# Key-weight product moved between the tables and the second gather; weight loads, block numbers and tile one-hots rearranged

### What is the reference?

```python
x = x + gnn(layernorm(x), src, dst, edge_type)      # x: 625 x 512, 10000 edges, 8 relations
x = x + ffn(layernorm(x))

def gnn(input, heads, tails, rel):
    h_self = input @ W_self.T + b_self
    H_all = einsum('rod,nd->rno', W_rel, input) + b_rel      # 16 tables of 625 x 512
    agg = segment_sum(H_all[rel, tails], heads) + segment_sum(H_all[rel + R, heads], tails)
    return relu(h_self + agg)

def ffn(x):                                          # G, H, DQK, DV, L = 8, 16, 128, 128, 100
    xn = l2norm(x) * gamma
    q = xn @ Wq + bq;  k, v = split(xn @ Wkv + bkv)
    w = silu(k @ aw1 + aw1_b) @ aw2 + aw2_b          # 100 landmarks
    w = (softmax(w, -1) / s + softmax(w, -2) / L) / 2
    kc, vc = einsum(k, w), einsum(v, w)
    z = softmax(q . kc / sqrt(128)) . vc             # per group and head
    h1 = silu(l2norm(z) * g1 @ w1 + b1)
    return silu(l2norm(h1) * g2 @ w2 + b2)
```

### What does the change do?

- `keys_weights` runs after the last table and before the second gather; ScalarE and VectorE split its result before their first tile of that gather.
- `wkt` lies where `wq_raw0` and `w1_raw` are and is loaded in one transfer during table 4. The four loads of `wkv` and the first loads of `wq_raw0` and `w1_raw` are issued when eight tiles of the second gather are left.
- Block numbers are read into registers by eights in both gathers.
- `tile_hot` and VectorE's operation that makes it are gone. GpSimd makes `tile_val` from `tile_no`, `tile_of` and `vals` in ten operations of 84 elements per group, and waits for `tile_of` alone.
- The self product takes blocks 2, 3, 4 ahead of the wait for `unpacked`, then blocks 0 and 1.

```diff
@@ -97,8 +97,11 @@
     ones = whole.put("ones", [128, 128])
     ones_r = whole.put("ones_r", [1, RB], F32R)
     colc = whole.put("colc", [128, C_END])
+    raw_at = whole.at
     wq_raw0 = whole.put("wq_raw0", [128, HU, D])
     w1_raw = whole.put("w1_raw", [128, HU, FH])
+    wkt = Shelf(raw_at).put("wkt", [128, G, D])
+    assert whole.at - raw_at == 4 * G * D
     kf = whole.put("kf", [128, G, L])
     vc_h = whole.put("vc_h", [L, G, DK], F32R)
     vc_l = whole.put("vc_l", [L, G, DK], F32R)
@@ -137,7 +140,6 @@
     wr_l = graph.put("wr_l", [128, 2, KB, D], F32R)
     late = Shelf(wr_at)
     wkv = late.put("wkv", [128, KB, 2 * G * DK])
-    wkt = late.put("wkt", [128, G, D])
     assert late.at <= graph.at
 
     msg_at = graph.at
@@ -173,7 +175,6 @@
     base_m = early.put("base_m", [EP, 2, NB])
     tb = [early.put(f"tb{i}", [1, MC]) for i in range(2)]
     lane_hot = early.put("lane_hot", [EP, SK, SB, MP], F32R)
-    tile_hot = early.put("tile_hot", [EP, SK, SB, MC])
     tile_val = early.put("tile_val", [EP, SK, SB, 2, MC], F32R)
     sorted_i = early.put("sorted_i", [MP, MC], I32)
     rel_i = early.put("rel_i", [MP, MC], I32)
@@ -249,7 +250,7 @@
     S = {n: sem(n) for n in (
         "edges_in", "cols_in", "consts", "pad_zero", "dve", "ln_var", "ln_sd", "rows_ready", "rows_t", "xn_hi",
         "xn_lo", "xg_ready", "wr_hi", "wr_lo", "table_mm", "hout_ready", "edge_cols", "blocks_ready",
-        "val_step", "vals_ready", "cs_mm", "cs_ready", "rank_mm", "hots_ready", "vals_hot", "sort_mm", "unpacked",
+        "val_step", "vals_ready", "cs_mm", "cs_ready", "rank_mm", "pos_ready", "hots_ready", "vals_hot", "sort_mm", "unpacked",
         "bself_in", "bself_hi", "bself_lo", "hot_ready", "msg_hi", "msg_lo", "seg_mm", "agg_mm", "x1_ready", "x1_saved",
         "lm_in", "kv_in", "a1_mm", "a1_hi", "a1_lo", "c1_ready", "hid_mm", "hid_ready", "wt_mm", "wt_ready",
         "wt2_max", "wt2_exp", "wt2_ready", "wt_t", "w_sh", "w_exp", "w_ready", "lm_mm", "lm_ev", "ct_ready",
@@ -282,7 +283,7 @@
 
     SORT_AT = [2 * NB + 1 + q * (6 * NB - 1) // SQ for q in range(SQ)]
     TILES_AT = [8 * NB + 1 + t // 2 if t < 2 * (8 * NB - 1) else 2 * R * NB - 1 for t in range(MD)]
-    KEYS_AT = MD + MD // 2
+    RL = 8
 
     def over_units(eng, step):
 
@@ -356,10 +357,8 @@
                     .then_inc(h_saved[j % 2][b], 16)
             if j + 2 < R2:
                 load_brel(j + 2, j % 2)
-            if j == 3:
-                sp.dma_start(wq_raw0[:, :, :].rearrange("p h d -> p (h d)"), wq_t[0]).then_inc(wq_in[0], 16)
-            if j == 5:
-                sp.dma_start(w1_raw[:, :, :].rearrange("p h d -> p (h d)"), wz_w1[0, 0]).then_inc(S["w1_in"], 16)
+            if j == 4:
+                sp.dma_start(wkt[:, :, :], wk_t).then_inc(S["lm_in"], 16)
             if j == 6:
                 sp.dma_start(a1w[:, :, :], aw1).then_inc(S["lm_in"], 16)
                 sp.dma_start(a2w[:, :], aw2).then_inc(S["lm_in"], 16)
@@ -367,12 +366,12 @@
                 sp.dma_start(rowc[:, 1:2], aw2_b).then_inc(S["lm_in"], 16)
 
         sp.wait_ge(S["table_mm"], NB * (R2 + 1))
-        for g in range(G):
-            sp.wait_ge(S["seg_mm"], MD + 2 * (g + 1))
-            sp.dma_start(wkt[:, g, :], wk_t[:, g, :]).then_inc(S["lm_in"], 16)
+        sp.wait_ge(S["a1_mm"], 1)
+        sp.wait_ge(S["seg_mm"], 2 * MD - MR)
         for kb in range(KB):
-            sp.wait_ge(S["seg_mm"], MD + 2 * G + 8 * (kb + 1))
             sp.dma_start(wkv[:, kb, :], w_kv[:, kb, :]).then_inc(S["kv_in"], 16)
+        sp.dma_start(wq_raw0[:, :, :].rearrange("p h d -> p (h d)"), wq_t[0]).then_inc(wq_in[0], 16)
+        sp.dma_start(w1_raw[:, :, :].rearrange("p h d -> p (h d)"), wz_w1[0, 0]).then_inc(S["w1_in"], 16)
 
         sp.wait_ge(S["agg_mm"], NB)
         sp.dma_start(bvb[:, :], b_v.to_broadcast([L, G * DK])).then_inc(S["kv_in"], 16)
@@ -493,13 +492,16 @@
         pool.wait_ge(S["vals_ready"], 3)
         for q in range(SQ):
             k = q % SK
-            pool.wait_ge(S["hots_ready"], 2 * (q + 1))
+            if q == 0:
+                pool.wait_ge(S["pos_ready"], 1)
             if q >= SK:
                 pool.wait_ge(S["sort_mm"], q + 1 - SK)
-            pool.tensor_tensor(tile_val[:, k, :, :, :],
-                               tile_hot[:, k, :, :].unsqueeze(2).to_broadcast([EP, SB, 2, MC]),
-                               vals[:, q * SB:(q + 1) * SB, :].unsqueeze(3).to_broadcast([EP, SB, 2, MC]),
-                               ALU.mult).then_inc(S["vals_hot"], 1)
+            for c in range(SB):
+                for a in range(2):
+                    e = q * SB + c
+                    ins = pool.tensor_scalar(tile_val[:, k, c, a, :], tile_no[:, :], tile_of[:, e:e + 1],
+                                             vals[:, e, a:a + 1], ALU.is_equal, ALU.mult)
+            ins.then_inc(S["vals_hot"], 1)
 
 
         pool.wait_ge(S["unpacked"], 2)
@@ -633,10 +635,9 @@
             for t in range(MD):
                 if i > SELF and TILES_AT[t] // NB == table_no(i):
                     split_msg(t)
+        hi_a1()
         for t in range(MD, 2 * MD):
             split_msg(t)
-            if t == KEYS_AT + MR:
-                hi_a1()
 
 
         act.wait_ge(S["ln_var"], 2)
@@ -823,9 +824,6 @@
 
                 dve.wait_ge(S["sort_mm"], q + 1 - SK)
             part = slice(q * SB, (q + 1) * SB)
-            dve.tensor_tensor(tile_hot[:, k, :, :], spread(tile_of[:, part], [EP, SB, MC]),
-                              tile_no[:, :].unsqueeze(1).to_broadcast([EP, SB, MC]), ALU.is_equal)\
-                .then_inc(S["hots_ready"], 1)
             dve.tensor_tensor(lane_hot[:, k, :, :], spread(lane_of[:, part], [EP, SB, MP]),
                               lane_no[:, :].unsqueeze(1).to_broadcast([EP, SB, MP]), ALU.is_equal)\
                 .then_inc(S["hots_ready"], 1)
@@ -889,6 +887,7 @@
         link(dve.tensor_copy(tile_of[:, :], pos_tile[:, :]))
         link(dve.scalar_tensor_tensor(out=lane_of[:, :], in0=tile_of[:, :], scalar=-float(MP), in1=pos[:, :],
                                       op0=ALU.mult, op1=ALU.add))
+        dve.nop().then_inc(S["pos_ready"], 1)
         split_wr(2)
         for n in range(NB + 1, 2 * NB):
             drain(n)
@@ -915,10 +914,9 @@
             lo(a1_l[:, :, :], ps[:, 7, 0:KB * L].rearrange("p (k l) -> p k l", k=KB), a1_h[:, :, :], "a1_lo")
             dve.tensor_tensor(c1[:, :], ps[0:L, 6, 0:1], rowc[:, 0:1], ALU.add).then_inc(S["c1_ready"], 1)
 
+        lo_a1()
         for t in range(MD, 2 * MD):
             split_msg(t)
-            if t == KEYS_AT + MR:
-                lo_a1()
 
 
         for b in range(NB):
@@ -1216,6 +1214,7 @@
         def sort(q):
 
             d, s, k = q // SN, q % SN, q % SK
+            pe.wait_ge(S["hots_ready"], q + 1)
             pe.wait_ge(S["vals_hot"], q + 1)
             for c in range(SB):
                 mm = pe.matmul(ps[:, d, 0:2 * MC], lane_hot[:, k, c, :],
@@ -1244,15 +1243,18 @@
             pe.matmul(dst, hot[:, k, 0:RB], msg_h[:, k, :], start=False, stop=False)
             pe.matmul(dst, hot[:, k, 0:RB], msg_l[:, k, :], start=False, stop=False).then_inc(S["seg_mm"], 1)
 
+        block_regs = {}
+
         def segments(ts):
-            if ts:
-                blocks = tile_blocks(ts[0] // MD, ts[0] % MD, len(ts))
-                for t, block_of in zip(ts, blocks):
-                    segment(t, block_of)
+            for t in ts:
+                d, n = t // MD, t % MD
+                if n % RL == 0:
+                    block_regs[d] = tile_blocks(d, n, min(RL, MD - n))
+                segment(t, block_regs[d][n % RL])
 
         def keys_weights():
 
-            pe.wait_ge(S["lm_in"], 16 * (4 + G))
+            pe.wait_ge(S["lm_in"], 16 * 5)
             pe.wait_ge(S["cols_in"], 16)
             pe.wait_ge(S["hout_ready"], NB * R2)
             for kb in range(KB):
@@ -1269,8 +1271,9 @@
             pe.wait_ge(S["wr_lo"], i + 1)
             if i == SELF:
 
-                pe.wait_ge(S["unpacked"], 2)
-                for b in range(NB):
+                for b in (2, 3, 4, 0, 1):
+                    if b == 0:
+                        pe.wait_ge(S["unpacked"], 2)
                     block_mm(i, b, ps[0:RB, b, :], False).then_inc(S["table_mm"], 1)
                 pe.wait_ge(S["bself_lo"], 1)
                 for b in range(NB):
@@ -1294,10 +1297,8 @@
                 ts = [t for t in range(MD) if TILES_AT[t] == n]
                 segments(ts)
 
-        for n in range(0, MD, MR):
-            segments([MD + m for m in range(n, min(n + MR, MD))])
-            if n <= KEYS_AT - MD < n + MR:
-                keys_weights()
+        keys_weights()
+        segments(range(MD, 2 * MD))
 
         for b in range(NB):
             pe.matmul(ps[0:RB, b, :], ones_r[:, :], bself_l[:, :], start=False, stop=True).then_inc(S["agg_mm"], 1)
```

### Where does the old version spend its time?

How to read it: one execution, slowest core, us unless ns; L and a number is a source line. 1 busy time by engine, 2 the same in 40 slices (tenths; PEclk the granted TensorE clock), 3 DMA queues, 4 the chain that set the end, 5 groups by cost and what they waited for, 6 DMA issues and landing times.

```text
span 2163.9 us, 34254 instructions
## 1 busy us (share of the span) xinstructions
PE 2032.2 (94%) x12526; PEld 1899.5 (88%) x12526; DVE 1293.5 (60%) x2391; ACT 701.2 (32%) x1011; POOL 954.1 (44%) x893
## 2 busy tenths in 40 slices
PE   6898997776799999999999999999999999999997
PEld 5776675345699999999999999999999999999995
DVE  5884665655455656655556565555565655556565
ACT  2111332432233333333333333333333333333342
POOL 2443444760244544444445444444454444444434
PEclk9999998575899999999999999999999999999999
DMA  4445665861121121111111211121112111211121
GB/s 149 156 169 177 235 241 179 270 190 51 48 82 63 63 85 77 66 62 70 73 62 62 91 71 66 62 78 65 62 62 98 66 64 62 81 62 62 44 87 44
DMA packets 52072, 208.66 MB, mean 96 GB/s; under 512 B 6284, under 2 KB 10412, under 8 KB 36914
## 3 DMA queue, kind: packets, MB, share of 16 engines
q1 hardware_dynamic: 38738, 164.42, 21.0%
q0 software_dynamic: 13280, 43.53, 6.5%
HBM read 184.83 MB, written 23.09 MB: 96 GB/s over the span
## 4 chain that ended last, share of the span: by engine, by line
PE 81%; DVE 6%; DMA 4%; issue 4%; POOL 3%; ACT 2%; SPq 0%; DVEq 0%; POOLq 0%; ACTq 0%
PE ps L1179 23%; PE ps L1181 23%; PE ps L1180 23%; PE ps L1374 5%; DMA msg<-h_table,row_i 3%; PE ps L1427 3%; POOL tile_val L499 2%; PE ps L1244 1%; ACT wr_h L590 1%; DVE msg_l L776 1%; PE ps L1245 1%; DVE wr_l L776 1%; DMA wr_raw<-in_w_rel_t 1%; ACT msg_h L590 0%; DVE ht_l L776 0%
## 5 line engine op out<-in xcount | busy, mean ns | idle before, releaser
L1179 PE MATMUL ps<-z_h,w_h 128*128 128x314 f32 x2048 | 641.2, 313 | 3.8 <-DVE acc L1036 3.8
L1181 PE MATMUL ps<-z_h,w_l 128*128 128x314 f32 x2048 | 630.1, 308 | 0.0
L1180 PE MATMUL ps<-z_l,w_h 128*128 128x314 f32 x2048 | 627.6, 306 | 0.0
L525 POOL TENSOR_TENSOR w_l<-w_raw,w_h 128x512 fp32r<-128x512 f32 x256 | 335.0, 1336 | 224.2 <-ACT w_h L590 219.9
L1179 PEld LDWEIGHTS ps<-z_h,w_h 128*128 128x128 f32 x2048 | 386.5, 189 | 5.8 <-DVE acc L1036 3.9
L1180 PEld LDWEIGHTS ps<-z_l,w_h 128*128 128x128 f32 x2048 | 387.4, 189 | 0.2
L1181 PEld LDWEIGHTS ps<-z_h,w_l 128*128 128x128 f32 x2048 | 385.8, 188 | 0.0
L552 POOL TENSOR_TENSOR prob<-prob,srec 125x400 f32<-125x400 f32 x160 | 136.6, 853 | 486.8 <-DVE srec L1059 486.8
L1036 DVE TENSOR_TENSOR acc<-acc,ps 128x314 f32<-128x314 f32 x512 | 239.3, 478 | 124.6 <-PE ps L1181 124.5
L685 ACT ACTIVATE prob<-prob 125x400 f32<-125x400 f32 x160 | 86.0, 538 | 528.3 <-DVE prob L1055 528.3
L569 POOL TENSOR_TENSOR zacc<-zacc,zsq 128x628 f32<-128x628 f32 x128 | 197.4, 1542 | 134.7 <-ACT zsq L710 134.7
(11 more groups left out here) (225 smaller groups left out, 3435.9 us busy)
## 6 DMA issues: line engine op xcount, KB each, us to landing
w_raw<-in_wz_w SPq DMA_DIRECT2D x64, 1024.0 KB, 4.8
wq_raw<-in_wq_t SPq DMA_DIRECT2D x32, 1024.0 KB, 6.7
h_table<-hout SPq DMA_DIRECT2D x80, 250.0 KB
wr_raw<-in_w_rel_t SPq DMA_DIRECT2D x17, 1024.0 KB, 9.0
brow<-bqk_rows SPq DMA_DIRECT2D x32, 195.3 KB
wkv<-in_w_kv SPq DMA_DIRECT2D x4, 1024.0 KB
brel<-in_b_rel SPq DMA_DIRECT2D x16, 250.0 KB
msg<-h_table,row_i POOLq DMA_INDIRECT x166, 5.4
```

What stands on the lines that cost most here:

```text
L525: pool.tensor_tensor(w1_l[f][:, h, :], w1_raw[:, h, :], w1_h[f][:, h, :].bitcast(F32), ALU.subtract).then_inc(S["w1_lo"], 1)
L1179: pe.matmul(dst, lh, rh, start=start, stop=False)
L1180: pe.matmul(dst, lh, rl, start=False, stop=False)
L1181: return pe.matmul(dst, ll, rh, start=False, stop=stop)
```

### What were the times without the change?

| | |
|---|---|
| median of three runs | 2164.38 us |
| profiled execution, its span | 2165.67 us, 2163.9 us |
| granted TensorE clock, mean | 0.957 |
| busy in the span: PE, DVE, ACT, POOL | 94%, 60%, 32%, 44% |
| L1260, key-weight product, first and last start | x64, 9.3 us busy, 439.6 to 448.6 us |
| L1263, its bias column | x16, 1.5 us busy |
| L499 tile_val on GpSimd | x32, 1591 to 1880 ns, 63.4 to 169.8 us |
| L517 gathers on GpSimd | x166, 180.2 to 489.7 us |
| PE, POOL busy in 400 to 420 us | 15.28, 15.73 of 20.00 us; granted clock 0.50 |
| PE, POOL busy in 440 to 460 us | 18.08, 10.92 of 20.00 us; granted clock 0.91 |

### What was predicted before the run?

Everything is decided in the first 500 us: TensorE is busy in the tables except for two waits, and GpSimd's issue of 83 transfers paces the second gather. -6.4 - 5 - 6.3 + 2, about -16 us, gives 2149 us, range 2138 to 2163.

### Did it help?

Run time went up by 4.2%.

The changed kernel takes 2254.37 us (2251.27 to 2256.07) against 2163.84 us (2162.51 to 2165.07) before, medians of four runs each: a ratio of 1.0417, 95% interval 1.0399 to 1.0435. It is slower by about 90 us.

The account below looks back on a forecast made before the run.

Parts of the forecast that it names:

- the price of a narrow operation: Sort, GpSimd's one-hots: ten operations of 84 elements take 2.6 to 3.2 us per group, against about 3.5 us on TensorE.
- The way to the other side: Sort: each small GpSimd operation takes about 450 ns, 32 groups at 4.7 us instead of 3.3, 2192 us; slower 0.12.
- The wait for unpacking: Before the self product: TensorE's 6.4 us wait for VectorE's unpacking is covered by three blocks of banks 2 to 4, -6.4.
- the block numbers read by eights: Both gathers: worth under 1 us, since TensorE shows hardly a gap between first-pass tiles.
- The sort's wait of 9.4 us: Sort: TensorE's wait for tile_val, held back by VectorE's tile_hot and lane_hot; -5 of the 9.4 us counted.
- The move of the key-weight product: From mid second gather to TensorE's idle 9.45 us before its first tile: removes GpSimd's 6.65 us idle stretch, -6.3.
- The late weight loads: End of the second gather: 6 MB issued when eight tiles are left slow the last gathers, +2 us, nothing else.

### Why was the prediction wrong?

The forecast was 2149 us, 16 us less than before; the kernel takes 2254.37 us, 90.5 us more than before.

**The main cause is the narrow form of the one-hot work on GpSimd.** Where one product of 840 elements took 1.59 us per group, ten comparisons of 84 elements with two column operands take 7.2 us, and there are 32 groups: 230 us of unbroken GpSimd work from 49.9 to 280.4 us. Before, TensorE came to a new group every 3.3 us or so (155.37 and 158.71 us are two such starts; 3.5 us is the mean of the whole sort), so now it waits, 80.2 us in all where it was 9.4, and its own work runs at a lower granted clock in between. The last sort product starts 107.6 us late. With this part alone in the kernel before it took 2268.06 us, 103.3 us more; with this part alone undone, the changed kernel took 2146.02 us, 18.7 us less than before.

**The step that failed: the price of a narrow operation.** The prediction gave ten operations 2.6 to 3.2 us, 260 to 320 ns each. It took that from two rows, 258 ns for 80 elements with int32 input and 623 ns for 160 float32 elements, and scaled them by width, as if an operation cost nothing at zero width. Neither row had float32 input, two steps and column operands together, and the two can't share a line. Like with like, 418 ns at 84 float32 elements (measured later, one step, one constant) and 623 ns at 160 give 2.7 ns an element and some 190 ns of constant part, so the int32 row was no guide. Measured by itself, the form of the change takes 637 ns, of which 357 do not depend on the width; inside the sort, beside VectorE, the mean step is 230.5 / 320 = 720 ns. By these figures the 7.2 us of a group are some 3.6 us of constant parts, 2.8 us of elements and 0.8 us of VectorE's work beside it (an estimate from 357 and 280 ns for each operation and the mean step of 720 ns). The Trainium skill, "GPSIMD Engine Reference", 3.1, says that an instruction there passes two software dispatch hops where VectorE has one. The 357 ns measured here are compatible with that, but no run here shows the hops, and that section gives no figure for them on GpSimd.

**The way to the other side was named but priced too low.** The prediction put 450 ns per operation and 4.7 us per group in one sentence, 2192 us, at a chance of 0.12. The mechanism was the right one. The size was 7.2 us per group: 637 ns for the form by itself, and the rest from VectorE beside it. The trace of the changed kernel shows the rest: from one narrow operation to the next it took 628 ns each of the 219 times that VectorE was idle, 628 ns in the 37 beside its bias addition alone, which reads one tile of SBUF and one of PSUM, and 1126 ns on average in the 59 beside a VectorE operation on two SBUF tiles (`lane_hot` or the low part of a weight table). These 59 hold 29.4 us of extra time.

**Doing it on GpSimd was a smaller fault than doing it in narrow pieces.** With the same one-hots on GpSimd in three wide operations per group the kernel took 2171.88 us, 82.5 us less. That is still 25.9 us above the version with the comparison on VectorE, since a group on GpSimd then takes 3.87 us undisturbed and 4.63 us on average, more than TensorE's step. The rest comes from VectorE: a comparison of 1.26 us took 3.32 us beside a VectorE subtraction of two SBUF tiles, and one of the narrow ones reached 3.44 us. The Trainium skill, "GPSIMD Engine Reference", section 8 ("Key points"), says that the engine shares its SBUF interfaces with VectorE and that they contend when a VectorE instruction has two SBUF inputs. The trace agrees: only steps beside such work are longer by more than 0.1 us (1126 ns on average against 628).

**The wait for unpacking was sized right.** TensorE waited 6.4 us for VectorE's unpacking of the sort, and the prediction took off all of it by giving TensorE three blocks of the self product first. The wait is gone in the changed kernel. With the one-hots back on VectorE the second gather is first issued 7.6 us earlier, though the sort ends 1 us later; that holds 6.4 us of this wait and at most some 2 us of the block numbers read by eights.

**The sort's wait of 9.4 us was never won back.** In the kernel before, TensorE waited that long for `tile_val`, and the prediction took off 5 us, since VectorE would no longer make `tile_hot`. It grew to 80.2 us with narrow operations, and is 9.6 us with the one-hots back on VectorE.

**The move of the key-weight product was right in direction and undersized.** In the middle of the second gather the product had made GpSimd stand idle for 6.65 us, and the forecast for moving it was -6.3 us. From first to last issue the second gather took 122.2 us before and 104.9 us in the changed kernel, -17.2 us. Some 6.3 us are the idle stretch; the other 11 us are GpSimd's issue operations themselves, 1109 ns on average before and 974 ns after, times 83. Before the change most of those behind the product took 1.2 to 1.4 us, and some 5 of the 11 us lay ahead of the product already (1067 ns on average over the first 54). In the kernel before, a VectorE comparison (`hot`) began inside 54 of the 83 issues, which took 1183 ns on average, the other 29 took 972 ns; in the changed kernel it began inside 28 (1021 ns), and the other 55 took 951 ns. That the comparison lengthens the issue is read from this and from no experiment, and what set the new phase (the product's place, or the loads of its weights) was not tried.

**The late weight loads cost three times what was counted.** Loads of 6 MB in all were moved to where eight transfers of the gather are left, and were given 2 us. Behind the last issue the path to the end of the segments took 7.2 us before (489.71 to 496.89) and 13.9 us after (571.31 to 585.16), 6.7 more: ScalarE waits up to 4.01 us for a message there. The trace puts it on the loads: they are issued from 567.88 us on, the last four transfers landed 7.2, 8.5, 9.9 and 11.1 us after their issue, and the sixteen ahead of these took 3.4 to 3.9 us. Before the change the last two took 4.2 and 4.4 us. With the one-hots back the same stretch takes 13.4 us, and with the one-hot part alone, where the loads stand at their old place, 7.0 us. No run moved the loads alone.

So the one-hots gave +103 us instead of -5. The other parts were forecast at -6.4 - 6.3 + 2 = -10.7 us and gave -18.7 together: the gather gave 11 us more than was counted, the block numbers some 2, and the loads took back 4 to 5. That the kernel without the narrow operations came out at 2146.02 us, near the forecast 2149, is luck: it lacks the 5 us of the sort's wait and has 11 us from the gather that nobody forecast.

### What carries over to other kernels?

Price a narrow operation by its constant part as well as its elements: find rows of the same engine, form, input type and operands at two widths, draw the line, and see what is left at zero width. Where the trace has no such pair, or the rows it has can't share a line, the price is unknown, and a margin of 2.6 to 3.2 us against a step of about 3.3 us doesn't carry a chance of 0.82. Splitting one wide operation into many to save an intermediate tile pays only if the constant part times the count is below what is saved; here ten constant parts were 3.6 us a group, more than TensorE's whole step of 3.3 us.

### What did the runs show of the hardware that was not expected?

- On GpSimd a two-step tensor_scalar on float32 costs 3.34 ns an element plus 357 ns with column operands; with two constants 84 elements take 496 ns, with one step and one constant 418 ns. A tensor_tensor product of 84 elements takes 327 ns and one of 840 takes 1.59 us, so 1.7 ns an element: half the price per element of the two-step form with one input tensor. The form with one step and one constant lies between (418 ns at 84 elements, 1262 ns at 420: 2.5 ns an element).
- The TensorE that waited was also slower: over the 230.59 us of the stretched sort the granted clock was 0.79, against 0.94 over the 148.26 us with three wide operations, and the same 550 matmuls kept it busy for 150.34 us instead of 119.90. Matmuls of a table block took 0.63 us instead of 0.39 behind waits of some 6 us. Since GpSimd set the pace (95.6% of the chain there), this cost nothing of its own.
- Beside VectorE operations on two SBUF tiles GpSimd's narrow operations took 1126 ns a step on average instead of 628, up to 3.4 us; beside one that reads SBUF and PSUM they kept their 628 ns.
- GpSimd's issue of an indirect transfer took 0.95 us at best; 39 of the 83 in the kernel before took over 1.1 us, and a VectorE comparison began inside all but one of these. Between the two kernels the issues differ by 11 us over 83 tiles.
